# Attention and ternary feed-forward on one core: one more key tile weighed in fp16 parts for half of the queries, a new engine order, and norm buffers of four slots

**Profiler page.** The page is one execution under the profiler, slowest core; times in us unless marked ns, Lnnn a source line. Parts: engine busy times, 40 slices in busy tenths (PEclk is TensorE's granted clock), DMA queues, the critical chain, the costliest instruction groups (busy, mean ns, idle before and its releaser), DMA issues.

```text
span 128.9 us, 3395 instructions
## 1 busy us (share of the span) xinstructions
PE 117.1 (91%) x1209; PEld 87.3 (68%) x1209; DVE 115.2 (89%) x416; ACT 87.4 (68%) x187; POOL 88.3 (69%) x149
## 2 busy tenths in 40 slices
PE   4896988999999999999997977999998989999990
PEld 1252545959678595875956762997886868697980
DVE  2899889899799998999989969699999999988993
ACT  3092393968959598694984899909694949596500
POOL 2349888098797988888899668563969697603340
PEclk9999999999999999999999999999999999999998
DMA  3992000000000000000000000001111102020204
GB/s 107 305 373 90 3 0 5 0 0 0 5 3 3 0 5 0 0 3 0 5 0 0 0 0 5 0 0 39 50 39 48 46 35 84 5 81 5 84 0 163
DMA packets 3040, 5.12 MB, mean 40 GB/s; under 512 B 464, under 2 KB 848, under 8 KB 3024
## 3 DMA queue, kind: packets, MB, share of 16 engines
q1 hardware_dynamic: 2880, 4.92, 10.6%
q10 hardware_dynamic: 144, 0.00, 0.1%
HBM read 2.82 MB, written 2.10 MB: 38 GB/s over the span
## 4 chain that ended last, share of the span: by engine, by line
DVE 42%; ACT 19%; PE 13%; issue 11%; POOL 10%; DMA 2%; DVEq 0%; POOLq 0%
ACT prob L336 10%; DVE psQ L551 8%; DVE xT_lo L527 5%; DVE bn L496 5%; DVE h_lo L593 4%; ACT p_hi L342 4%; DVE x L620 4%; POOL xn L427 3%; POOL rms L448 3%; PE psO L865 3%; DMA x<-in_x 2%; DVE v_lo L571 2%; DVE mv L509 2%; DVE on_diag L604 2%; DVE v_s L564 2%
## 5 line engine op out<-in xcount | busy, mean ns | idle before, releaser
L427 POOL TENSOR_SCALAR xn<-x,nmean,rstd 128x128 f32<-128x128 f32 x56 | 25.5, 468 | 8.6 <-DVE rstd L586 6.8
L336 ACT ACTIVATE prob<-psS,nbias,scl 128x512 f32<-128x512 f32 x32 | 24.5, 776 | 5.0 <-DVE nbias L556 4.9
L433 POOL TENSOR_TENSOR p_lo<-prob,p_hi 128x512 f16<-128x512 f32 x18 | 20.3, 1159 | 5.3 <-ACT p_hi L342 5.3
L593 DVE SCALAR_TENSOR_TENSOR h_lo<-h_hi,psS 128x512 f16<-128x512 f16 x32 | 20.7, 679 | 1.9 <-ACT h_hi L358 1.8
L551 DVE TENSOR_REDUCE psQ<-psS 128x1 f32<-128x512 f32 x32 | 20.7, 690 | 0.7 <-PE psS L835 0.7
L351 ACT ACTIVATE psS<-psS 128x512 f32<-128x512 f32 x32 | 17.7, 597 | 1.2 <-PE psS L880 1.2
L358 ACT ACTIVATE h_hi<-psS 128x512 f16<-128x512 f32 x32 | 17.7, 623 | 0.0
L496 DVE BATCH_NORM_STATS2 bn<-x 128x6 f32<-128x128 f32 x64 | 13.7, 278 | 1.9 <-DMA x<-in_x 1.9
L849 PE MATMUL psO<-v_hi,p_hi 128*128 128x128 f16 x72 | 13.3, 220 | 0.9 <-DVE v_lo L571 0.8
L879 PE MATMUL psS<-xT_hi,tern 128*128 128x512 f16 x32 | 12.2, 380 | 1.6 <-DVE h_lo L593 1.6
L415 POOL TENSOR_TENSOR root<-mv,p_half 128x8 f32<-128x8 f32 x8 | 13.1, 1638 | 0.7
(11 more groups left out here) (148 smaller groups left out, 339.1 us busy)
## 6 DMA issues: line engine op xcount, KB each, us to landing
x<-in_x SPq DMA_DIRECT2D x8, 256.0 KB, 5.1
out<-x SPq DMA_DIRECT2D x7, 256.0 KB, 2.0
ffn_w<-in_w_up_t SPq DMA_DIRECT2D x1, 256.0 KB, 4.4
ffn_w<-in_w_down_t SPq DMA_DIRECT2D x1, 256.0 KB, 4.6
out<-x SPq DMA_DIRECT2D x2, 128.0 KB, 1.7
w_nat<-in_w SPq DMA_DIRECT2D x1, 192.0 KB, 2.9
b_col<-in_b_cols ACTq DMA_DIRECT2D x1, 1.5 KB, 3.0
```

The source lines that it names most:

```text
L336: nc.scalar.activation(prob[:, s % 2, j, :], psS[j][:, :], ACT.Exp, bias=nbias[:, j:j + 1], scale=scl[:, EXP_SCALE:EXP_SCALE + 1], accum_o ...
L427: last = nc.gpsimd.tensor_scalar(xn[:, u, t * D:(t + 1) * D], x[:, n % GROUPS, t * D:(t + 1) * D], nmean[:, u, t:t + 1], rstd[:, u, t:t + ...
L433: nc.gpsimd.tensor_tensor(p_lo[:, s % 2, j, :], prob[:, s % 2, j, :], p_hi[:, s % 2, j, :], ALU.subtract).then_inc(plo_pool, 1)
L593: nc.vector.scalar_tensor_tensor(out=h_lo[:, s % 2, c, :], in0=h_hi[:, s % 2, c, :], scalar=-1.0 / S_H, in1=psS[c][:, :], op0=ALU.mult, op ...
```

**Starting point.**

| | before |
|---|---|
| time, median of 3 runs | 130.66 us (130.59 to 130.69) |
| profiled execution, its own time | 130.68 us |
| span of the profiled execution | 128.9 us |
| TensorE (PE) busy | 117.1 us, 91% |
| VectorE (DVE) busy | 115.2 us, 89% |
| ScalarE (ACT) busy | 87.4 us, 68% |
| GpSimd (POOL) busy | 88.3 us, 69% |
| granted TensorE clock | 0.996 |
| chain that ended last | DVE 42%, ACT 19%, PE 13%, issue 11%, POOL 10% |

**Computes.**

```python
def attn(x, W, b):
    q, k, v = split(einsum('bsd,fd->bsf', x, W) + b, 3)
    a = softmax(einsum('bik,bjk->bij', q, k) / 128, axis=1)     # over the queries
    return einsum('bij,bjk->bik', a, v)
def ternary_linear(x, w):
    alpha = mean(abs(w))
    w_t = sign(w) * (abs(w) > 0.5 * alpha)
    return einsum('bsd,fd->bsf', x / (rms(x) + 1e-8), w_t)
def ffn(x):
    return ternary_linear(gelu(ternary_linear(x, w_up)), w_down)
x = x + attn(layernorm(x))     # x: 8 groups of 512 tokens of 128 features, f32
x = x + ffn(layernorm(x))      # w_up: 512 x 128, w_down: 128 x 512
```

**Change tried.** The fourth key tile gets an fp16 high part and remainder for the first two of the four query tiles; for the other two query tiles its product stays in f32. The values are split for all four key tiles. In steps 1 to 6 ScalarE has a new order, in which `x_head` comes after the second of the high parts; in VectorE's order `kq_rest` comes ahead of the statistics of a later group, and `combine_stats` moves. The norm buffers get four slots, the negated mean is dropped (the norm subtracts the mean instead), and in the feed-forward half the statistics of groups 12 to 15 come at other places in VectorE's order. The second part of the weighing of the last attention step moves as well. The new loop bodies of TensorE, and of ScalarE in the feed-forward half, are left out here; they hold the same calls in the same order as before.

```diff
     F = wup_d.shape[1]
     TILES = TOKENS // P
     FC = F // P
...
         tern = sb("tern", [P, 2, F], F16)
         tern_half = sb("tern_half", [P, F], F16)
 
-        bn = sb("bn", [P, 2, TILES, 6])
-
-        mv = sb("mv", [P, 2, 3, TILES])
-        nmean = sb("nmean", [P, 2, TILES])
-        root = sb("root", [P, 2, 2, TILES])
-        den = sb("den", [P, 2, TILES])
-        rstd = sb("rstd", [P, 2, TILES])
+        bn = sb("bn", [P, 4, TILES, 6])
+
+        mv = sb("mv", [P, 4, 3, TILES])
+        root = sb("root", [P, 4, 2, TILES])
+        den = sb("den", [P, 4, TILES])
+        rstd = sb("rstd", [P, 4, TILES])
         p_half = sb("p_half", [P, 2, TILES])
         m_half = sb("m_half", [P, TILES])
         xn = sb("xn", [P, 2, TILES * D])
...
         kq_lo = sb("kq_lo", [P, TOKENS], F16)
         nbias = sb("nbias", [P, TILES])
         prob = sb("prob", [P, 2, TILES, TOKENS])
-        p_hi = sb("p_hi", [P, 2, P_SPLIT, TOKENS], F16)
-        p_lo = sb("p_lo", [P, 2, P_SPLIT, TOKENS], F16)
+        p_hi = sb("p_hi", [P, 2, TILES, TOKENS], F16)
+        p_lo = sb("p_lo", [P, 2, TILES, TOKENS], F16)
         psums = sb("psums", [P, TILES])
         rsums = sb("rsums", [P, TILES])
         v_s = sb("v_s", [P, 2, TILES, D])
-        v_hi = sb("v_hi", [P, 2, P_SPLIT, D], F16)
-        v_lo = sb("v_lo", [P, 2, P_SPLIT, D], F16)
+        v_hi = sb("v_hi", [P, 2, TILES, D], F16)
+        v_lo = sb("v_lo", [P, 2, TILES, D], F16)
 
         abs_w = sb("abs_w", [P, 2, F])
         h_hi = sb("h_hi", [P, 2, FC, TOKENS], F16)
...
                 return range(0, 2)
             return range(0, TILES) if n == A_END - 1 else range(0)
 
+        def split_queries(j):
+
+            return slice(0, TOKENS if j < TILES - 1 else Q_SPLIT * P)
+
         def splits(s):
 
             return max(0, min(s, A_END - 2))
...
 
             def p_head(s, j):
                 act.wait_ge(exp_done, 4 * s + j + 1)
-                nc.scalar.copy(p_hi[:, s % 2, j, :], prob[:, s % 2, j, :]).then_inc(phi_ready, 1)
+                q = split_queries(j)
+                nc.scalar.copy(p_hi[:, s % 2, j, q], prob[:, s % 2, j, q]).then_inc(phi_ready, 1)
 
             def v_head(s):
                 act.wait_ge(vs_ready, s + 1)
-                nc.scalar.copy(v_hi[:, s % 2, :, :], v_s[:, s % 2, 0:P_SPLIT, :]).then_inc(vhi_ready, 1)
+                nc.scalar.copy(v_hi[:, s % 2, :, :], v_s[:, s % 2, :, :]).then_inc(vhi_ready, 1)
 
             def gelu(s, c):
 
...
             kq_head(0)
             x_head(1)
             for s in range(A_END):
+                if 0 < s < A_END - 1:
+                    kq_head(s + 1)
+                    exp(s, 0)
+                    exp(s, 1)
+                    p_head(s, 0)
+                    exp(s, 2)
+                    exp(s, 3)
+                    p_head(s, 1)
+                    x_head(s + 2)
+                    p_head(s, 2)
+                    v_head(s)
+                    p_head(s, 3)
+                    continue
                 if s == 0:
                     exp(0, 0)
                 if s + 1 < A_END:
...
             pool.wait_ge(pool_b, 1)
 
             def roots(n):
-                u = n % 2
+                u = n % 4
                 pool.wait_ge(stats_ready, n + 1)
-                nc.gpsimd.tensor_scalar(nmean[:, u, :], mv[:, u, 0, :], -1.0, 0.0, ALU.mult, ALU.add)
                 nc.gpsimd.tensor_scalar(mv[:, u, 2, :], mv[:, u, 1, :], LN_EPS, S_N**-2 if n < A_END else RMS_EPS**2,
                                         ALU.add, ALU.mult).then_inc(var_ready, 1)
                 pool.wait_ge(var_ready, n + 1)
...
                 else:
                     pool.wait_ge(rstd_done, n + 1)
                 for t in pool_tiles(n):
-                    last = nc.gpsimd.tensor_scalar(xn[:, u, t * D:(t + 1) * D], x[:, n % GROUPS, t * D:(t + 1) * D],
-                                                   nmean[:, u, t:t + 1], rstd[:, u, t:t + 1], ALU.add, ALU.mult)
+                    last = nc.gpsimd.tensor_scalar(xn[:, n % 2, t * D:(t + 1) * D], x[:, n % GROUPS, t * D:(t + 1) * D],
+                                                   mv[:, u, 0, t:t + 1], rstd[:, u, t:t + 1], ALU.subtract, ALU.mult)
                 last.then_inc(xn_pool, 1)
...
             def p_rest(s, j):
-                pool.wait_ge(phi_ready, P_SPLIT * splits(s - 1) + j + 1)
-                nc.gpsimd.tensor_tensor(p_lo[:, s % 2, j, :], prob[:, s % 2, j, :], p_hi[:, s % 2, j, :],
+                q = split_queries(j)
+                pool.wait_ge(phi_ready, TILES * splits(s - 1) + j + 1)
+                nc.gpsimd.tensor_tensor(p_lo[:, s % 2, j, q], prob[:, s % 2, j, q], p_hi[:, s % 2, j, q],
                                         ALU.subtract).then_inc(plo_pool, 1)
 
...
             apply_norm(2)
             compare_below(1)
             for s in range(A_END):
+                if 0 < s < A_END - 1:
+                    if s >= 2:
+                        p_rest(s - 1, 0)
+                    if s >= 2:
+                        p_rest(s - 1, 1)
+                    if s >= 2:
+                        p_rest(s - 1, 2)
+                    if s >= 2:
+                        p_rest(s - 1, 3)
+                    if s + 2 < A_END:
+                        roots(s + 2)
+                    if pool_tiles(s + 2):
+                        apply_norm(s + 2)
+                    if s + 3 >= A_END:
+                        roots(s + 3)
+                    continue
                 if s >= 1:
                     if s >= 2:
-                        for j in range(P_SPLIT):
+                        for j in range(TILES):
                             p_rest(s - 1, j)
                     if s + 2 < A_END:
                         roots(s + 2)
...
                 last.then_inc(bn_done, 1)
 
             def combine_stats(n):
-                u = n % 2
-                if n >= 2:
-
-                    if n - 2 < A_END:
-                        dve.wait_ge(rstd_done, n - 1)
+                u = n % 4
+                if n >= 4:
+
+                    if n - 4 < A_END:
+                        dve.wait_ge(rstd_done, n - 3)
                     else:
-                        dve.wait_ge(root_ready, n - 1 - A_END)
+                        dve.wait_ge(root_ready, n - 3 - A_END)
                 dve.wait_ge(bn_done, n + 1)
                 for t in range(TILES):
                     last = nc.vector.bn_aggr(mv[:, u, 0:2, t], bn[:, u, t, :])
                 last.then_inc(stats_ready, 1)
...
 
             def v_rest(s):
                 dve.wait_ge(vhi_ready, splits(s))
-                nc.vector.tensor_tensor(v_lo[:, s % 2, :, :], v_s[:, s % 2, 0:P_SPLIT, :], v_hi[:, s % 2, :, :],
+                nc.vector.tensor_tensor(v_lo[:, s % 2, :, :], v_s[:, s % 2, :, :], v_hi[:, s % 2, :, :],
                                         ALU.subtract).then_inc(vlo_ready, 1)
 
             def add_attention(s):
...
             combine_stats(2)
 
             for s in range(A_END):
+                if 0 < s < A_END - 1:
+                    if s >= 2:
+                        add_attention(s - 2)
+                    divide_values(s - 1)
+                    x_rest(s + 1)
+                    maximum(s, 0)
+                    if s == A_END - 2:
+                        norm_reciprocal(s + 2)
+                    maximum(s, 1)
+                    if s >= 2:
+                        v_rest(s - 1)
+                    exp_bias(s, 0)
+                    maximum(s, 2)
+                    maximum(s, 3)
+                    if s > 3:
+                        combine_stats(s + 3)
+                    exp_bias(s, 1)
+                    kq_rest(s + 1)
+                    if s == A_END - 3:
+                        apply_norm(s + 2)
+                    else:
+                        token_stats(s + 4 if s > 3 else s + 3)
+                    if s == 3 or s == A_END - 3:
+                        token_stats(s + 4)
+                    if s <= 3:
+                        combine_stats(s + 3)
+                    continue
                 if s >= 2:
                     add_attention(s - 2)
                 if s >= 1:
...
             norm_reciprocal(A_END + 2)
             combine_stats(A_END + 3)
             ternary(1)
+            token_stats(A_END + 4)
             h_rest(A_END, 0)
             h_rest(A_END, 1)
             h_rest(A_END, 2)
             h_rest(A_END, 3)
-            token_stats(A_END + 4)
-            for s in range(A_END + 1, B_END - 1):
-                if s > A_END + 1:
-                    x_rest(s + 1)
+            token_stats(A_END + 5)
+            norm_reciprocal(A_END + 3)
+            combine_stats(A_END + 4)
+            h_rest(A_END + 1, 0)
+            x_rest(A_END + 2)
+            token_stats(A_END + 6)
+            mean_square(A_END)
+            h_rest(A_END + 1, 1)
+            h_rest(A_END + 1, 2)
+            combine_stats(A_END + 5)
+            h_rest(A_END + 1, 3)
+            add_attention(A_END - 1)
```

(75 more changed lines are left out.)

**After the run.** Slower: a run takes 9.1% more time than it did.

The changed kernel took 142.76 us (141.46 to 142.91, 4 runs), the kernel before beside it 130.63 us (130.59 to 130.69): a ratio of 1.0906, 95% interval 1.0841 to 1.0971. It is 12 us slower.

The account below looks back on a forecast made before the run. The prediction took a ScalarE-VectorE loop to bound the attention steps and VectorE the feed-forward half from 86 to 102 us. Savings of 1.5 and 1.2 us sum to 2.7 us; a little held back gives 128.3 us, between 126.4 and 130.6 us.

Parts of the forecast that it names:

- the account of GpSimd: Attention steps: the added half remainder costs GpSimd about 0.58 us per step, against 0.19 to 0.41 us for the negated mean.
- the worst case: Attention steps: weighing waits 0.4 us for GpSimd's late work in each of six, giving 131.2 us; chance of slower 0.17.
- The shorter loop in the attention steps: ScalarE-VectorE loop: x_head ahead of the third high part removes 0.51 us, net 0.35; counted 0.25 for six steps, 1.5 us.
- The half tile: Attention steps: VectorE's remainder of the values grows by a third, about 0.15 us per step; nothing further counted for TensorE.
- The feed-forward order: Feed-forward half: two of four statistics sets move to where VectorE waited, saving 1.2 us of the 1.7 us.

**Why the prediction was wrong.**

The main cause of the measured outcome: GpSimd's norm, which added a negated mean before and subtracts the mean now, takes 0.80 us for a tile instead of 0.45 us. Over 56 tiles that is 20 us of GpSimd (25.5 to 45.6 us), and GpSimd's share of the chain of work that ended last rose from 10% to 45%. With only GpSimd's subtract turned into an add, on the same operands, the changed kernel took 129.2 us instead of 142.76 us; with the negated mean put back it took 130.27 us; and the kernel before with the subtracting norm and its four slots, but nothing else of the change, took 138.17 us.

- **The step that failed** was the account of GpSimd. The prediction set the added half remainder (GpSimd's share of the new fp16 key tile, 0.58 us a step) against the negated mean that falls away (0.19 to 0.41 us), and took the norm itself as it was. It named the removal as a saving, and did not see that the removal changes the operation of an instruction that runs four times a step: 4 x 0.34 = 1.4 us more, several times what the negated mean had cost. The forecast of 128.3 us, its upper bound of 130.6 us and the worst case of 131.2 us all missed for this reason. The worst case named the right engine, for a cause that could not have made 12 us; six waits of 0.4 us on top of 128.3 us would by themselves give 130.7 us and not 131.2 us.
- **Why so much of it reached the time.** GpSimd had waited before (69% busy). In the changed kernel one attention step costs it 9.03 us in a row against steps of 7.7 to 8.2 us before, and TensorE's transposes wait 13.2 us for its norms instead of 2.4 us. Behind the last weighing with fp16 key tiles, where the new parts play no role, the changed kernel still lost 4.3 us, which points to the norm and away from the weighing. The costs do not add up simply: the subtract cost 7.5 us in the kernel before (138.17 - 130.71, measured beside each other) and 12.5 us in the changed one (142.76 - 130.27, measured at different times). A fall of TensorE's clock, told below, is in the second figure; that the rest of the difference comes of the half remainders, which make GpSimd's list longer, is not shown.
- **Without the slow norm** the forecast range would have been met, but by luck. The changed kernel with an add at the old price and no negated mean took 129.2 us, inside the forecast range, but its attention half (from VectorE's first bias to its last) was 0.5 us longer than before instead of 1.5 us shorter, and the rest was 1.9 us shorter instead of 1.2 us. Leaving out the negated mean was worth about 1.1 us there (130.27 - 129.2).
- **The shorter loop in the attention steps** (x_head ahead of the third high part) was forecast at 1.5 us with the half tile, the fp16 parts of the fourth key tile, in place. With the half tile and the negated mean back, the attention half takes 55.82 us against 55.47 us before, so nothing of it came. Without the half tile it takes 53.99 us, 1.5 us less than before. That this is the forecast's figure is no proof of the term: the forecast had already taken off 0.15 us a step for the half tile. No run moves x_head alone, and without the half tile the chain runs through TensorE's matmuls from 20.7 to 48.2 us, where the forecast had TensorE follow the loop.
- **The half tile** was given nothing for TensorE and 0.15 us a step, 0.9 us in six, for a longer remainder of the values on VectorE. It costs the attention half 55.82 - 53.99 = 1.8 us. This term was mis-sized. Where that remainder ran nearly undisturbed, in two of six steps, it grew from 0.55 to 0.71 us, as forecast; in the other four it took 0.83 to 1.19 us, as GpSimd's longer row of remainders ran into it. The six together grew by 2.05 us (3.44 to 5.49 us), about 1.0 us by the size and 1.1 us by the waits. In one step it began at 52.12 us, GpSimd's row ended at 52.77 us, and it ended at 53.31 us. The Trainium skill, "SBUF — State Buffer", section "SBUF: two separate sides", says that VectorE's second pair of ports is shared with GpSimd under an exclusive lock, which an operation of VectorE with two SBUF inputs needs against one of GpSimd that reads SBUF, and that the one that comes second is blocked for the whole instruction. The trace agrees: the remainder, which has two SBUF inputs, outlasted GpSimd's row by 0.54 us, and GpSimd's next short instruction took 0.51 us instead of 0.20 us, up to VectorE's end. What the other pieces of the half tile cost, ScalarE's fourth high part and TensorE's fp16 products, no run parts from this.
- **The feed-forward order** was forecast at 1.2 us. Put into the kernel before, with the four slots and the new place of the last attention step's weighing, it shortens what follows VectorE's last attention bias by 55.52 - 54.19 = 1.3 us. This term held for the three together.

What was not tried: the subtracting norm with the half tile away, and whether the price lies with subtract as such on GpSimd or with subtract in front of a multiply.

**What to carry to other kernels.**

Dropping a helper instruction by putting another operation into its consumer is a change of price for the consumer, and counts times the consumer's instances: measure the new form of the instruction on that engine before adding up the saving. When an instruction's minimum moves with its median, read it as a new price; when only median and maximum move, look for what it collided with. And when work is added to GpSimd, look at what VectorE does at the moment at which GpSimd's row now ends.

**What the runs showed of the hardware.**

- GpSimd's 128x128 f32 norm of one input and two per-partition scalars takes 0.45 us as add and multiply and 0.80 us as subtract and multiply; VectorE takes 0.34 us for either. The Trainium skill, "GPSIMD Engine Reference", section "4.1 Engine selection", calls GpSimd about twice as slow on elementwise operations of two inputs, and with one input roughly at line rate. Here, with one tensor input, it is 1.3 times VectorE's time with add and 2.4 times with subtract, so for the subtracting form the measurement decides.
- GpSimd and VectorE's remainder of the values met in the kernel before too. Four of its sixteen negated means on GpSimd took 0.41 us instead of 0.19 us, and each began while VectorE's remainder ran and ended 0.05 to 0.06 us behind it, as here (timeline, start us, duration us):

```profile
52.48 0.55 DVE L571 TENSOR_TENSOR v_lo<-v_s,v_hi 128x384 f16<-128x384 f32 x1
...
52.67 0.41 POOL L407 TENSOR_SCALAR nmean<-mv 128x4 f32<-128x4 f32 x1
```

- TensorE's clock fell once in the attention and feed-forward steps of the changed kernel. TensorE stood idle for 2.58 us before a weighing. The matmuls behind that wait were spaced 0.055 us for the first 1.3 us, and 0.107 us from 76.92 us on (timeline, start us, duration us):

```profile
75.59 0.22 PE L936 MATMUL psO<-v_hi,p_hi 128*128 128x128 f16 x1 [2.58 <-issue]
...
76.92 0.31 PE L936 MATMUL psO<-v_hi,p_hi 128*128 128x128 f16 x1
77.03 0.31 PE L937 MATMUL psO<-v_lo,p_hi 128*128 128x128 f16 x1
77.13 0.31 PE L938 MATMUL psO<-v_hi,p_lo 128*128 128x128 f16 x1
```

The stretches around it (length, then busy us of PE, PEld, DVE, ACT and POOL, then the granted clock) show 0.81 there, between the levels of 2.4 and 1.2 GHz, and 1.00 before:

```profile
66.00:72.00 6.00, 5.92 (x62) 4.48 (x63) 5.79 (x19) 5.81 (x14) 5.83 (x7) 1.00 0.01 3
72.00:80.00 8.00, 5.42 (x61) 5.10 (x60) 5.07 (x18) 3.34 (x9) 7.83 (x10) 0.81 0.00 0
```

GpSimd was still at the remainders of that step, the last of which began at 74.8 us. At the spacing from before the fall the 3 us from 76.92 to 79.91 us would have been about 1.5 us. The four executions agree with this: the three with a mean granted clock of 0.986 to 0.988 took 142.62 to 142.91 us, the one with 0.998 took 141.46 us. So about 1.2 to 1.5 of the 12 us came in this way.
